# A transformer layer with routed experts: the routing groups cut as 4, 4, 3 and 5 images

**Trace summary.** The page is one execution under the profiler, slowest core; times in us unless marked ns, Lnnn a source line. Parts: engine busy times, 40 slices in busy tenths (PEclk is TensorE's granted clock), DMA queues, the critical chain, the costliest instruction groups (busy, mean ns, idle before and its releaser), DMA issues.

```text
span 576.6 us, 13228 instructions
## 1 busy us (share of the span) xinstructions
PE 510.0 (88%) x3742; PEld 418.4 (73%) x3743; DVE 236.8 (41%) x1083; ACT 267.3 (46%) x1003; POOL 200.1 (35%) x186
## 2 busy tenths in 40 slices
PE   4689889999999999926999998999999999999980
PEld 3466556566556566615899997999999999999970
DVE  2777777787788777611222311111111111111110
ACT  1267687778877887712144332333333333333310
POOL 3131133323542552341333454333333333333221
PEclk9999999999999999966999999999999999999995
DMA  8890020203131131415666667566666666666615
GB/s 260 269 306 2 19 93 20 93 19 101 30 92 51 60 73 39 129 48 189 193 181 178 178 183 181 157 177 175 178 182 175 189 178 173 169 180 180 177 18 155
DMA packets 50999, 78.55 MB, mean 136 GB/s; under 512 B 10528, under 2 KB 39472, under 8 KB 50768
## 3 DMA queue, kind: packets, MB, share of 16 engines
q1 hardware_dynamic: 40160, 66.80, 36.0%
q0 software_dynamic: 8592, 10.58, 11.1%
q10 hardware_dynamic: 2208, 0.71, 0.6%
HBM read 68.27 MB, written 11.90 MB: 139 GB/s over the span
## 4 chain that ended last, share of the span: by engine, by line
PE 44%; DMA 5%; issue 2%; POOL 1%; DVE 1%; POOLq 0%; SPq 0%; DVEq 0%
PE psVO L974 21%; PE psS L962 12%; PE psP L962 10%; DMA fold<-xn_dram,sel 3%; DMA sum_dram<-fold,sel 2%; PE psQK L950 1%; DMA sel<-meta_dram 1%; POOL meta_dram L435 1%; POOL sum_dram L489 0%; POOLq L70 0%; DVE fold L1365 0%; PE psVO L846 0%; DVE fold L1361 0%; PE psG L877 0%; DVE fold L1356 0%
## 5 line engine op out<-in xcount | busy, mean ns | idle before, releaser
L974 PE MATMUL psVO<-xw,prob 128*128 x624 | 141.7, 380 | 0.8 <-DVE fold L1361 0.8
L974 PEld LDWEIGHTS psVO<-xw,prob 128*128 128x128 f32 x624 | 115.5, 190 | 15.6 <-issue 1.2
L489 POOL DMA_INDIRECT sum_dram<-fold,sel x39 | 61.8, 1583 | 169.2 <-DMA sel<-meta_dram 116.7
L589 ACT ACTIVATE prob<-prob,smin 128x128 f32<-128x128 f32 x256 | 99.5, 394 | 10.8 <-DVE smin L1140 9.1
L682 ACT ACTIVATE prob<-psS,b1T 128x128 f32<-128x128 f32 x160 | 45.5, 368 | 103.7 <-PE psS L962 98.7
L682 ACT ACTIVATE prob<-psP,b1T 128x128 f32<-128x128 f32 x152 | 43.2, 373 | 84.0 <-PE psP L962 80.2
L424 POOL TENSOR_TENSOR rstd<-ve,minus_half 128x1 f32<-128x1 f32 x32 | 32.7, 1020 | 139.7 <-DVE ve L1103 139.6
L962 PEld LDWEIGHTS psS<-fold,w1c 128*128 128x128 f32 x640 | 76.2, 196 | 1.9 <-DVE fold L1356 1.0
L962 PE MATMUL psS<-fold,w1c 128*128 128x128 f32 x640 | 76.8, 279 | 0.6 <-DVE fold L1356 0.6
L962 PEld LDWEIGHTS psP<-fold,w1c 128*128 128x128 f32 x608 | 70.7, 192 | 3.0 <-DVE fold L1356 2.1
L962 PE MATMUL psP<-fold,w1c 128*128 128x128 f32 x608 | 71.1, 275 | 1.8 <-DVE fold L1356 1.8
(11 more groups left out here) (165 smaller groups left out, 534.9 us busy)
## 6 DMA issues: line engine op xcount, KB each, us to landing
w1c<-in_L_ffn_W SPq DMA_DIRECT2D x39, 1024.0 KB
xw<-in_x SPq DMA_DIRECT2D x16, 512.0 KB, 8.1
xw<-in_L_ffn_W SPq DMA_DIRECT2D x8, 1024.0 KB
sum_dram<-h_all SPq DMA_DIRECT2D x17, 128.0 KB
xn_dram<-xn SPq DMA_DIRECT2D x16, 128.0 KB
out<-sum_dram SPq DMA_DIRECT2D x4, 512.0 KB, 5.6
relb<-in_L_ffn_b SPq DMA_DIRECT2D x1, 1024.0 KB
sel<-meta_dram SPq DMA_DIRECT2D x39, 2.0 KB
```

Source lines behind the costliest of these rows:

```text
L489: pool.indirect_dma_start(out=sum_dram.ap()[0:EARLY_B * S if j < EARLY else N_TOK + P, :], out_offset=bass.IndirectOffsetOnAxis(ap=row_no[ ...
L589: i = act.activation(blk, blk, ACT.Exp, bias=smin[:, k:k + 1], scale=-1.0, accum_out=ssum[:, k:k + 1])
L974: i = pe.matmul(psVO[:, 0:D], hT[u][:, c * P:(c + 1) * P], xw2[:, bass.ds(e * (HC * D) + c * D, D)], start=(c == 0), stop=(c == HC - 1))
```

**Timings so far.**

| what | value |
|---|---|
| time, median of 3 (lowest to highest) | 576.78 us (576.09 to 579.31) |
| profiled execution, its own time | 578.61 us |
| its span | 576.6 us, 13228 instructions |
| TensorE matmul busy | 510.0 us, 88% |
| VectorE, ScalarE, GpSimd busy | 41%, 46%, 35% |
| mean granted TensorE clock | 0.971 of full |

**Reference program.**

```python
h = L0_tok(x)                         # softmax over the 4 groups, (16, 128, 256)
n = layernorm(h)
q, k, v = (heads(n @ W.T) for W in (Wq, Wk, Wv))        # 16 heads of 16
h = h + (softmax(q @ k.T * 0.25 + position_bias) @ v) @ Wo.T
n = layernorm(h)
gates = softmax(n @ Wg + bg); top 2 of 8 experts, renormalised
h = h + sum over the two experts e of  g_e * (gelu(n @ W1[e] + b1[e]) @ W2[e] + b2[e])
```

**Modification.** The groups become 4, 4, 3 and 5 images (`BATCHES`), so that the early tiles rest on the first 11 images, and EARLY becomes 14 of the same 39 tiles. Buffers grow to five images. GpSimd's scatters of the first group go two per step into steps 7 to 10, those of the second into steps 11 to 13, and those of the third into steps 14 (four) and 15 (two), where before the third group's eight stood behind step 15; the last group's stand at tiles 6 to 10 instead of 8 to 11. The reciprocal square root of image 14's second norm (`rstd_of(1, ...)`) stands behind those scatters in both kernels. On VectorE, `spread` stands ahead of `second_norm` in every step, and the table of the early tiles is built between steps 14 and 15 instead of 15 and 16. TensorE's and ScalarE's loops over groups are unrolled. The routing of the last group moves to earlier tiles.

```diff
-EARLY_B = 3 * (B // 4)
+BATCHES = ((0, 4), (4, 4), (8, 3), (11, 5))
+NB = max(n for _, n in BATCHES)
+EARLY_B = BATCHES[-1][0]
 EARLY = (EARLY_B * S * TOPK - E * (P - 1)) // P
...
# GpSimd
+            record_steps = ((7, 0, 0, 2), (8, 0, 2, 4), (9, 0, 4, 6), (10, 0, 6, 8), (11, 1, 0, 2), (12, 1, 2, 6),
+                            (13, 1, 6, 8), (14, 2, 0, 4), (15, 2, 4, 6))
...
-                if batch is not None:
-                    scatter_records(batch, half * NG, (half + 1) * NG)
+                for at, g, a, b in record_steps:
+                    if at == i:
+                        scatter_records(g, a, b)
...
             step(B - 1, nxt=False)
-            scatter_records(B // NG - 2, 0, NG * TOPK)
-            rstd_of(1, ln2, LN2_N * (B - 2) + 3, ln2_pow)
...
             pool.wait_ge(xn2_out, 16 * EARLY_B)
+            rstd_of(1, ln2, LN2_N * (B - 2) + 3, ln2_pow)
             gather(0)
             gather(1)
+            gather(2)
             rstd_of(1, ln2, LN2_N * (B - 1) + 3, ln2_pow)
-            gather(2)
...
-                if 8 <= j < 12:
-                    scatter_records(B // NG - 1, (j - 8) * TOPK, (j - 7) * TOPK)
+                if 6 <= j < 11:
+                    scatter_records(len(BATCHES) - 1, (j - 6) * TOPK, (j - 5) * TOPK)
...
# TensorE, behind the first part
             tile(1, 1, 0)
+            turn_xn2(B - 1, None)
             tile(2, 0, 1)
-            turn_xn2(B - 1, None)
+            gate_logits(B - 1)
             tile(3, 1, 1)
-            gate_logits(B - 1)
+            ranks(len(BATCHES) - 1, B)
             tile(4, 0, 2)
             tile(5, 1, 2)
-            ranks(B // NG - 1, B)
...
# VectorE
                 if back:
                     reciprocals(i - 1, 1 - u)
+                if back:
+                    spread(i - 1)
                 if late:
                     second_norm(i - 2)
-                if back:
-                    spread(i - 1)
...
-            step(B - 2, 0, done=(B - 5, 3), gate=g)
-            step(B - 1, 1, nxt=False, done=(B - 4, 0), place=g)
             dve.wait_ge(gp_late, 4)
             tile_table(0, EARLY, 0, False)
-            step(B, 0, front=False, nxt=False, done=(B - 3, 1))
+            image_step(B - 1, nxt=False)
+            image_step(B, front=False, nxt=False)
             tiles_taken()
```

More of the change, by code:

```diff
@@ L118, in vit_layer_kernel @@
         lg_all = sb("lg_all", [P, B * E])
[L119 to L128, removed]
+        top8 = sb("top8", [P, NB * E])
+        index8 = sb("index8", [P, NB * E], U32)
+        picked = sb("picked", [P, NB * TOPK])
+        hot = sb("hot", [P, NB * TOPK * E])
+        at_row = sb("at_row", [P, NB * TOPK * E])
+        below = sb("below", [P, NB])
+        second_e = sb("second_e", [P, NB])
+        gate_sum = sb("gate_sum", [P, NB])
+        counts = sb("counts", [P, (NB + 1) * E])
+        pos_f = sb("pos_f", [P, NB * TOPK])
         pos = sb("pos", [P, B * TOPK], I32)
@@ L169, in vit_layer_kernel @@
         c_ge, c_gt = (fold[0:1, 1280 + i * LATE * E:1280 + (i + 1) * LATE * E] for i in range(2))
[L170 to L173, removed]
+        at = 1280 + 2 * LATE * E
+        c_w, incl = (fold[0:1, at + i * E * E:at + (i + 1) * E * E] for i in range(2))
+        c_e, c_off, c_in, tile_no = (fold[0:1, at + 128 + i * LATE:at + 128 + (i + 1) * LATE] for i in range(4))
+        at += 128 + 4 * LATE
+        c_step, c_room, taken_step = (fold[0:1, at + i * E:at + (i + 1) * E] for i in range(3))
+        taken = fold[0:1, at + 3 * E:at + 4 * E + 1]
         psS = [ps("psS0"), ps("psS1")]
@@ L431, in scatter_records @@
                 own_wait(pool)
-                for i in range(g * NG * TOPK + a, g * NG * TOPK + b):
+                for i in range(BATCHES[g][0] * TOPK + a, BATCHES[g][0] * TOPK + b):
                     if i >= 2 and i % 2 == 0:
@@ L438, in scatter_records, with step @@
                         in_=meta[:, i * META:(i + 1) * META], in_offset=None).then_inc(scat, 16)
-            def step(i, front=True, late=True, nxt=True, batch=None, half=0):
+            record_steps = ((7, 0, 0, 2), (8, 0, 2, 4), (9, 0, 4, 6), (10, 0, 6, 8), (11, 1, 0, 2), (12, 1, 2, 6),
+                            (13, 1, 6, 8), (14, 2, 0, 4), (15, 2, 4, 6))
+            def step(i, nxt=True, late=True):
                 if nxt:
                     rstd_of(0, ln1, LN1_N * (i + 1) + 3, ln1_pow)
-                if front:
-                    mask_keys(pool, i, 1)
+                mask_keys(pool, i, 1)
                 if late:
                     rstd_of(1, ln2, LN2_N * (i - 2) + 3, ln2_pow)
-                if batch is not None:
-                    scatter_records(batch, half * NG, (half + 1) * NG)
[L451 to L455, removed]
+                for at, g, a, b in record_steps:
+                    if at == i:
+                        scatter_records(g, a, b)
             pool.iota(tile_no, pattern=[[1, LATE]], base=0, channel_multiplier=0,
@@ L465, in _ @@
             step(0, late=False)
-            for i in range(1, NG + 2):
+            for i in range(1, B - 1):
                 step(i, late=i > 1)
-            for g in range(B // NG - 2):
-                group(g)
-            step(B - 2)
             step(B - 1, nxt=False)
-            scatter_records(B // NG - 2, 0, NG * TOPK)
-            rstd_of(1, ln2, LN2_N * (B - 2) + 3, ln2_pow)
             def gather(j):
@@ L640, in gate_exps @@
                 act.wait_ge(gate_exp_in, g + 1)
-                act.activation(second_e[:, :], below[:, :], ACT.Exp).then_inc(gate_exp, 1)
+                n = BATCHES[g][1]
+                act.activation(second_e[:, 0:n], below[:, 0:n], ACT.Exp).then_inc(gate_exp, 1)
             select_tanh(0, 1)
@@ L654, in _ @@
             select_exps(1, NG, B)
[L655 to L667, removed]
+            gated = {first + n + 2: g for g, (first, n) in enumerate(BATCHES[:-1])}
+            for i in range(3, B - 1):
+                step(i, i % 2, batch=gated.get(i))
+            step(B - 1, 1, nxt=False, batch=gated.get(B - 1))
+            step(B, 0, front=False, nxt=False)
             act.wait_ge(pv_ps, NCH * B)
@@ L692, in _ @@
             hidden_activation(3, 1)
+            gate_exps(len(BATCHES) - 1)
             hidden_activation(4, 0)
-            gate_exps(B // NG - 1)
             hidden_activation(5, 1)
@@ L874, in ranks @@
                 pe.wait_ge(lg_sb, last)
-                pe.matmul(psG[:, RKC:RKC + (NG + 1) * E], ones[:, :], counts[:, :], start=True, stop=False)
-                for n in range(1, NG + 1):
-                    pe.matmul(psG[:, RKC + n * E:RKC + (NG + 1) * E], ones[:, :], counts[:, 0:(NG + 1 - n) * E],
+                n = BATCHES[g][1]
+                pe.matmul(psG[:, RKC:RKC + (n + 1) * E], ones[:, :], counts[:, 0:(n + 1) * E], start=True, stop=False)
+                for k in range(1, n + 1):
+                    pe.matmul(psG[:, RKC + k * E:RKC + (n + 1) * E], ones[:, :], counts[:, 0:(n + 1 - k) * E],
                               start=False, stop=False)
-                pe.matmul(psG[:, RKC:RKC + NG * E], before[:, :], counts[:, E:(NG + 1) * E],
+                pe.matmul(psG[:, RKC:RKC + n * E], before[:, :], counts[:, E:(n + 1) * E],
                           start=False, stop=True).then_inc(rank_ps, 1)
@@ L895, in step @@
                 if batch is not None:
-                    ranks(batch, batch * NG + 5)
+                    ranks(batch, i - 2)
                 if back:
@@ L930, in _ @@
             select_logits(1, NG, B)
[L931 to L943, removed]
+            placed = {first + n + 3: g for g, (first, n) in enumerate(BATCHES[:-1])}
+            for i in range(3, B - 1):
+                step(i, i % 2, batch=placed.get(i))
+            step(B - 1, 1, nxt=False, batch=placed.get(B - 1))
+            step(B, 0, front=False, nxt=False)
             def turn_xs(j, u, k):
@@ L1194, in top_index, with top_views @@
                               in_values=lg_all[:, bass.ds(b * E, E)]).then_inc(top_step, 1)
-            hot_v = hot[:, :].rearrange("p (n k e) -> p n k e", n=NG, k=TOPK)
+            def top_views(g):
+                n = BATCHES[g][1]
+                return n, hot[:, 0:n * TOPK * E].rearrange("p (n k e) -> p n k e", n=n, k=TOPK)
             def gate_inputs(g):
-                dve.wait_ge(top_step, 2 * NG * (g + 1))
-                tops = chunks(top8[:, :], NG, E)
-                dve.tensor_tensor(below[:, :].unsqueeze(2), tops[:, :, 1:2], tops[:, :, 0:1], ALU.subtract) \
+                first, n = BATCHES[g]
+                dve.wait_ge(top_step, 2 * (first + n))
+                tops = chunks(top8[:, 0:n * E], n, E)
+                dve.tensor_tensor(below[:, 0:n].unsqueeze(2), tops[:, :, 1:2], tops[:, :, 0:1], ALU.subtract) \
@@ L1202, in gate_inputs @@
                     .then_inc(gate_exp_in, 1)
-                dve.tensor_copy(chunks(picked[:, :], NG, TOPK), chunks(index8[:, :], NG, E)[:, :, 0:TOPK]) \
```

(69 more changed lines are left out.)

**Forecast.** The prediction took TensorE to bound both parts, nearly standing still where they meet. From 576.8 us it took 11.7 us for the earlier records' request and 4 us for the steady steps, giving 561 us, range 555 to 567.

**Effect.** Faster: a run takes 2.3% less time than it did.

The changed kernel takes 564.89 us (median of 4 runs, 563.88 to 565.29) where the kernel before took 577.76 us beside it: a ratio of 0.977, with a 95% interval of 0.9745 to 0.9796. The spans of the two profiled executions are 576.6 us before and 563.5 us after.

A forecast was written before the change was run, and what follows sets the result against it.

The forecast's parts named there:

- The wait that looked like the price: Where the parts meet, TensorE's 10.36 us wait for spread reciprocals; the forecast took the first records as the last wait.
- When the request comes: Where the parts meet: last early scatters land at about 246.4 us, so records are asked for 11.7 us earlier.
- From the request to the first product: At the start of the tiles: the 8.2 us from records' request to first product stay, so it starts near 254.6 us.
- The image steps: Steady steps: spread reciprocals come about half a microsecond sooner ahead of the norm; 4 us over some thirteen steps.
- The table between steps 14 and 15: Late image steps: building the early tiles' table fills time in which VectorE mostly idles, about 0.
- The slow start: First tile: TensorE's clock of 0.65 over 5.6 us left as it is; without it 2 us more would go.
- The strongest way to end slower: Between the tiles: five scatter pairs at 7.73 us put gathers about 20 us behind, some 581 us; slower had chance 0.03.

**Why the prediction was right, and which term was off.**

**The main cause.** The request for the first tile's records came 29.55 us behind image 15's query and key products before, and 18.05 us after: 11.5 of the 13.1 us by which the profiled execution became shorter. Most of that is the place of the third group's scatters, for which the request waits. With everything of the change kept and only these six scatters moved back behind step 15, the request came 25.82 us behind and the kernel took 569.88 us instead of 564.89: 7.8 of the 11.5 us, and 5.0 us of the kernel's time. The other 3.7 us are left for the three-image group (six scatters instead of eight, and its ranks a step earlier), the table's place and the spread. The spread alone brought 1.1 us there in the kernel before, and putting it back in the changed one cost nothing there (17.45 us); the others were not tried by themselves.

**The wait that looked like the price was not it.** Before, TensorE waited 10.36 us where the parts meet for the reciprocals of the softmax sums, which VectorE's `spread` lays out. Taking that wait away alone, by putting the spread ahead of the second norm in the kernel before, moved it: TensorE then waited 7.49 us for the norm itself and 5.68 us for the gather of the first tokens. The kernel took 571.58 us beside 578.37, and of this gain 5.0 us came in the image steps and 1.1 us up to the request. The prediction read this rightly, as records and not reciprocals being the last wait.

**When the request comes: right, with a little luck.** The forecast let the last scatters land when the first pair had landed before, 11.7 us ahead of the old request, beside 4 us from the image steps. Measured: -11.50 and -4.08 us. Two differences nearly cancel in this: the scatters landed 17.01 us behind image 15's products and not 17.8 us, and from there to the request 1.04 us passed, to which the forecast gave nothing.

**From the request to the first product: the term that failed.** The forecast left the 8.2 us from the request to the first tile's product as they were. They became 11.36 us, and these 3.1 us are most of the miss (561 forecast, 564.89 measured, with the kernel before at 577.76 beside it instead of the 576.78 that the sum started from). Of them 0.9 us are on the way to the gather's issue (2.68 us before, 3.61 after), and 2.2 us in the gather (4.27 before, 6.47 after). The earlier request met transfers that had been over by then in the kernel before. With the load of the expert biases, issued at 238.54 us, cut from 1 MB to 128 KB, the gather was issued 2.48 us behind the request, and also the scatters landed 1.0 us sooner. With the second tile's 1 MB of weights asked for behind the third records (at 252.11 us instead of within 0.4 us of the gather), the gather took 3.01 us and the kernel 562.61 us. The Trainium skill's page "DMA: Bandwidth & Descriptors", section "Issuing engines are not separate DMA queues", says that transfers started by different engines run on the same DMA engines and interleave; the trace agrees, with 6.47 us against 3.01 us for one gather.

What stays open is why the gather became 2.2 us slower with the change. The weights close by lengthen it, but they were close by before as well (issued 0.75 us behind it). Where the second load was issued 0.4 to 1.0 us behind the gather it took 4.27, 4.42, 4.80, 5.95, 6.42 and 6.47 us in six kernels, and the distance of the issues does not put these in order. The bias load alone does not decide it either: it was long issued (238.50 us) when the kernel with late scatters gathered at 252.91 us, and that gather took 6.42 us.

**The image steps: right.** Forecast 4 us for the spread ahead of the norm; 4.08 us were measured with the whole change, 5.00 us with the order alone, and 192.76 against 192.30 us, nothing, with the rest of the change and the old order. TensorE's wait for the reciprocals between 100 and 240 us fell from 6.1 to 1.0 us, of which some came back as a wait for the transposed input.

**The table between steps 14 and 15, counted as 0: probably not free.** It lies on the chain that ended last, with one operation of 1.66 us that took 0.16 us before, and TensorE waited 0.5 us for the mask of step 15 behind it. GpSimd, too, stood idle 3.26 us in step 15 (0.67 us before) until VectorE had the variance for image 13's reciprocal root, which stands ahead of the last pair of scatters. This root came 7.91 us behind image 15's products instead of 6.36 us, though the pair's rows in the list were known since 219.7 us, when the first scatter of its group was issued. The root came at 7.91 us also with the spread put back and with the scatters put back, so neither of these makes the difference. Neither the table nor that pair was moved by itself, so what the 1.5 us cost in the kernel's time is not shown.

**The slow start, left as it was: nearly.** The forecast kept TensorE's lower clock at the start of the tiles. The clock over their first 5.6 us was 0.74 of full instead of 0.65, and the first product took 5.24 us instead of 5.69. All the tiles together took 0.85 us less; the other 0.4 us of that are within what this stretch varied by (287.58 to 290.61 us over all seven executions).

**The strongest way to end slower did not come.** The forecast feared that the last group's five pairs of scatters, at 7.73 us each, would put GpSimd's gathers behind between the tiles. They never starved TensorE: in the tiles behind the first it waited 1.2 us in all for gathers, against 2.5 us before.

**What to carry to other kernels.**

Where one phase hands over to the next, look for the request that the next phase's first transfer waits for, and follow it back: the longest wait of the busiest engine at that place may be only the first of several that end together, and removing it alone moves it. Scatters that wait for each other in pairs belong into the steps as their indices come. A smaller group just ahead of the hand-over leaves fewer of them for its last step; how much the smaller group itself is worth was not tried here. When a small transfer moves to an earlier time, list what large transfers are then under way, and keep those that are not needed first behind it.

**What the runs showed of the hardware.**

Moving the table between steps 14 and 15 put it beside GpSimd's mask. Timeline of the changed kernel:

```profile
227.38 1.89 POOL L263 TENSOR_TENSOR kbd<-qkT,hmask 128x1024 f32<-128x1024 f32 x1 [1.75 <-ACT qkT L567]
227.64 1.66 DVE L1318 TENSOR_SCALAR tile_e<-fold 1x14 int32<-1x14 f32 x1
```

A VectorE operation on 14 elements took 1.66 us and ended at 229.30 us, when GpSimd's ended at 229.27; before, on 16 elements and with GpSimd idle, it took 0.16 us. The other way round, in the kernel before GpSimd's mask in step 15 took 2.94 us when VectorE's mask (1.22 us) had started 0.04 us ahead of it, against a median of 1.89 us:

```profile
231.30 1.22 DVE L259 TENSOR_TENSOR kbd<-qkT,hmask 128x1024 f32<-128x1024 f32 x1 [1.73 <-ACT qkT L570]
231.34 2.94 POOL L259 TENSOR_TENSOR kbd<-qkT,hmask 128x1024 f32<-128x1024 f32 x1 [8.84 <-ACT qkT L570]
...
244.86 0.16 DVE L1327 TENSOR_SCALAR tile_e<-fold 1x16 int32<-1x16 f32 x1
```

The Trainium skill's page "SBUF — State Buffer", section "SBUF: two separate sides", says that VectorE and GpSimd share one port pair under an exclusive lock, and that whoever starts second is blocked for the whole instruction; it limits this to VectorE operations in a two-port performance mode, or with two SBUF inputs against a GpSimd operation that reads SBUF. Both rows agree with it: VectorE's mask has two inputs in SBUF, and the 14-element operation fits if it ran in such a mode, which no row shows.

A pair of small scatters needs very different times to land. The pairs of the kernel before followed each other every 3.7 us once the DMA engines were nearly quiet. The second scatter of the pair issued at 233.31 and 234.64 us in the changed kernel alone took 7.00 us, with 1 MB of expert weights issued at 234.91 us and the biases at 238.54 us. With the biases cut to 128 KB it took 5.98 us; the weights were not moved by themselves, so the rest of the difference is not shown to be theirs.
